# Expert gates ahead of the recurrence scans, and a recurrence output that is copied before it is squared

## The diff under test

On VectorE, in the cycle of p = 4, `gates` now stands behind the last chunk of the forget gate and ahead of the scans and the factors, where it stood behind the factors. On ScalarE its exponential stands after the first of the four exponentials of rank 1 (and the evacuation of k) and not after the last. In `hidden_tokens` the copy of the recurrence output out of PSUM comes first; the two squares with their sums come after it, wait for it, and read the copy in SBUF.

```diff
             def hidden_tokens(q, bank=None):
                 act.wait_ge(s["h_ps"], q + 1)
-                for j in range(2):
-                    src = from_halves()[:, :, j, :] if bank is None else tile2(bank[:, j * 128:(j + 1) * 128])
-                    act.activation(tile2(sq[:, j * 128:(j + 1) * 128]), src, ACT.Square,
-                                   accum_out=ssq[:, j:j + 1]).then_inc(s["ssq_ready"], 1)
                 dst = row_halves(h_tok) if bank is None else h_tok[:, :]
                 src = from_halves() if bank is None else bank[:, 0:T]
                 act.activation(dst, src, ACT.Copy).then_inc(s["htok_ready"], 1)
+                act.wait_ge(s["htok_ready"], q + 1)
+                for j in range(2):
+                    act.activation(sq[:, j * 128:(j + 1) * 128], h_tok[:, j * 128:(j + 1) * 128], ACT.Square,
+                                   accum_out=ssq[:, j:j + 1]).then_inc(s["ssq_ready"], 1)
...
                     k_evac(n + 1, (p + 1) % PAIRS)
+                if q2 is not None and p == 4:
+                    gate_exp(q2)
                 for c in range(1, 4):
                     exp(n, p, 1, c)
...
-                if q2 is not None and p == 4:
-                    gate_exp(q2)
...
                     forget_chunk(q1, 3)
+                if q2 is not None and p == 4:
+                    gates(q2)
+                if q1 is not None and p == 4:
                     scans(q1)
                     stabilized(q1)
                     denominators(q1)
...
                     moments_in(q0)
-                if q2 is not None and p == 4:
-                    gates(q2)
                 if q1 is not None and p == 4:
                     denominator_chunk(q1, 0)
                     denominator_chunk(q1, 1)
```

## The program it belongs to

```python
# x: (16, 256, 128) float32, one layer
x = x + recurrence(layernorm(x))     # gates i, f, o, z = layernorm(x) @ W + b, then per step:
    m_next = maximum(f_t + m, i_t); i_s = exp(i_t - m_next); f_s = exp(f_t + m - m_next)
    c = f_s * c + i_s * tz_t; n = f_s * n + i_s; h = o_t * (c / (n + EPS_N))
    out = out / sqrt(mean(square(out)) + EPS_RMS) * scale
x = x + experts(layernorm(x))
    h = relu(layernorm(x @ rW1.T + rb1) * ln_g + ln_b); probs = softmax(h @ rW2.T + rb2)
    tp, ti = top_k(probs, 2); tp = tp / tp.sum()        # the gates of the two chosen experts
    # 8 experts, each attention with 16 heads of width 8 over 256 tokens; sum of experts, weighted by the gates
```

## Baseline

| | |
|---|---|
| median of 3 runs | 1081.76 us (1080.79 to 1082.24) |
| profiled execution | 1082.55 us, span 1080.5 us |
| mean granted TensorE clock | 0.95 of full |
| busy: TensorE matmul / VectorE / ScalarE / GpSimd | 966.6 / 893.9 / 825.2 / 697.5 us |
| chain that ended last | PE 63%, DVE 18%, ACT 12%, issue 5% |

### Its profile

How to read it: one execution, slowest core, us unless ns; L and a number is a source line. 1 busy time by engine, 2 the same in 40 slices (tenths; PEclk the granted TensorE clock), 3 DMA queues, 4 the chain that set the end, 5 groups by cost and what they waited for, 6 DMA issues and landing times.

```text
span 1080.5 us, 33543 instructions
## 1 busy us (share of the span) xinstructions
PE 966.6 (89%) x12222; PEld 724.4 (67%) x12222; DVE 893.9 (83%) x2195; ACT 825.2 (76%) x2646; POOL 697.5 (65%) x850
## 2 busy tenths in 40 slices
PE   3678989899898998989899898998989899899997
PEld 2456766677666776767677676776766677677775
DVE  6688888989888888888989888888888988887762
ACT  2377969689696977969689696977969689697974
POOL 2156757667575775757668575775757667576765
PEclk8598999999899998989999898999989999999999
DMA  6000000000000000000000000000000000000000
GB/s 193 1 2 2 2 7 0 5 0 0 5 0 5 0 0 5 0 5 0 5 0 0 5 0 5 0 0 5 0 5 0 5 1 2 7 2 7 2 6 7
DMA packets 9503, 7.94 MB, mean 7 GB/s; under 512 B 1896, under 2 KB 8176, under 8 KB 9456
## 3 DMA queue, kind: packets, MB, share of 16 engines
q1 hardware_dynamic: 9024, 7.04, 2.1%
q10 hardware_dynamic: 432, 0.26, 0.1%
HBM read 5.20 MB, written 2.10 MB: 7 GB/s over the span
## 4 chain that ended last, share of the span: by engine, by line
PE 63%; DVE 18%; ACT 12%; issue 5%; POOL 1%; DMA 0%; DVEq 0%; POOLq 0%; ACTq 0%
PE ps_mv L872 20%; PE ps_s L995 17%; PE ps_mv L1025 15%; PE ps_t L1011 10%; ACT prob L414 6%; ACT probT L422 3%; DVE negmax L694 3%; DVE g_e L660 3%; DVE rdn L563 1%; DVE q_m L676 1%; DVE run_m L547 1%; DVE o_m L713 1%; DVE goh L647 1%; DVE gate L657 1%; DVE run_n L548 1%
## 5 line engine op out<-in xcount | busy, mean ns | idle before, releaser
L260 POOL TENSOR_TENSOR prob<-prob,fac 128x512 f32<-128x512 f32 x512 | 518.8, 1044 | 286.7 <-DVE fac L707 286.6
L414 ACT ACTIVATE prob<-ps_s,negmax 128x256 f32<-128x256 f32 x1024 | 479.0, 489 | 129.4 <-DVE negmax L694 129.4
L694 DVE TENSOR_REDUCE negmax<-ps_s 128x2 f32<-128x512 f32 x512 | 330.5, 683 | 39.2 <-PE ps_s L995 37.8
L995 PE MATMUL ps_s<-k_m,q_m 64*128 64x256 f32 x2048 | 282.0, 402 | 65.5 <-DVE xs L717 51.3
L422 ACT ACTIVATE probT<-ps_t 128x1024 f32<-128x1024 f32 x256 | 266.8, 1042 | 66.8 <-PE ps_t L1011 65.5
L995 PEld LDWEIGHTS ps_s<-k_m,q_m 64*128 64x128 f32 x2048 | 182.6, 191 | 119.6 <-issue 82.4
L1025 PE MATMUL ps_mv<-probT,v_m 128*64 128x256 f32 x2048 | 245.4, 382 | 0.2 <-DVE o_m L713 0.2
L414 ACT ACTIVATION_READ_ACCUMULATOR prob<-ps_s,negmax 128x1 f32 x1024 | 227.2, 222 | 0.0
L1025 PEld LDWEIGHTS ps_mv<-probT,v_m 128*64 128x64 f32 x2048 | 150.0, 139 | 76.7 <-issue 7.1
L1011 PEld LDWEIGHTS ps_t<-ident,prob 64*128 64x128 f32 x4096 | 159.8, 141 | 49.3 <-issue 44.3
L1011 PE MATMUL ps_t<-ident,prob 64*128 64x64 f32 x4096 | 182.2, 228 | 1.9 <-ACT probT L422 1.9
(11 more groups left out here) (126 smaller groups left out, 829.2 us busy)
## 6 DMA issues: line engine op xcount, KB each, us to landing
out<-xs SPq DMA_DIRECT2D x16, 128.0 KB, 1.8
xs<-in_x SPq DMA_DIRECT2D x1, 640.0 KB, 9.5
q_w<-in_qW SPq DMA_DIRECT2D x1, 512.0 KB, 4.9
k_w<-in_kW SPq DMA_DIRECT2D x1, 512.0 KB, 5.8
v_w<-in_vW SPq DMA_DIRECT2D x1, 512.0 KB, 6.5
v_b<-in_vb SPq DMA_DIRECT2D x1, 512.0 KB, 7.4
o_w<-in_oW SPq DMA_DIRECT2D x1, 512.0 KB, 7.9
w_gates<-in_W ACTq DMA_DIRECT2D x1, 256.0 KB, 3.3
```

The lines of the kernel that those rows point to most:

```text
L260: pool.tensor_tensor(pr, pr, bc(fac[:, u * 4 + 2 * h:u * 4 + 2 * h + 2], T), ALU.mult).then_inc(s["scaled_ready"], 1)
L414: act.activation(prob[u][:, c * T:(c + 1) * T], ps_s[r][:, c * T:(c + 1) * T], ACT.Exp, bias=negmax[:, u * 4 + c:u * 4 + c + 1], accum_out ...
L694: dve.tensor_reduce(negmax[:, u * 4 + 2 * h:u * 4 + 2 * h + 2], ps_s[r][:, h * 512:(h + 1) * 512].rearrange("p (c k) -> p c k", c=2), AX.X ...
L995: last = pe.matmul(ps_s[r][:, h * 512 + j * T:h * 512 + (j + 1) * T], q_m[p % 2][64 * h:64 * h + 64, r * T + j * 128:r * T + (j + 1) * 128 ...
```

## On the chip

New time over old: 0.9912, so faster.

The changed kernel takes 1071.2 us, the median of six runs (1070.41 to 1076.2), against 1082.38 us before: a ratio of 0.9912 (95% interval 0.9888 to 0.9936). 49 us were forecast, 11 came.

A forecast was written before the change was run, and what follows sets the result against it. The prediction took TensorE to carry the chain of waits in most cycles and VectorE in that of rank 4. 1081.8 us minus 34 (gates) minus 18 (clock) plus 3 (copy first) gave 1033 us, range 1020 to 1053.

The forecast's parts named there:

- The gates run about 2.6 us faster where GpSimd is idle: VectorE, cycle of rank 4: gates ahead of scans and factors take 2.6 us off the path in 13 sequences, 34 us.
- The reason: VectorE shares something with a working GpSimd, so a small product takes 965 ns in the median, 174 ns at its shortest.
- GpSimd's scalings start 1.5 us later, inside its slack: GpSimd, cycle of rank 4: its four scalings would start about 1.5 us later, which its slack would absorb.
- The forecast's way to a slower kernel: Later factors and ScalarE's wait for the logit difference delay the transposes, some 0.5 us a sequence, 1089 us; chance of slower 0.03.
- With the wait cut to 1.4 us the clock probably never falls: TensorE's wait for the residual, cut from 4.00 to 1.4 us, would probably leave its granted clock full.
- if it falls all the same, 1051 us: If TensorE's clock falls despite the shorter wait, the kernel would take about 1051 us.
- The clock is worth 1.4 us a sequence: TensorE after the residual wait: a clock that stays full saves 1.4 us a sequence, 18 us over 13 sequences.
- Copy before squares loses 0.2 us a sequence on ScalarE: At rank 0 ScalarE is the bound and waits for its own copy: about 0.2 us longer per sequence, 3 us lost.

The follow-up runs named there:

- gates alone: The changed kernel with hidden_tokens as before, so only the gates and their exponential are moved: 1077.62 us, ratio 0.9982; again on one chip 1078.48 us, 0.9982.

## Review

### Why the forecast was wrong

The kernel was forecast at 1033 us (1020 to 1053) from 1081.8 and came out at 1071.2, a ratio of 0.9912; on another chip the same change measured 0.9947. The direction was right, the size was not.

**Main cause.** The gates did leave VectorE's path, but TensorE then ran into a second wait, 2.29 us for a small copy at the end of GpSimd's queue, by a way the forecast did not follow. With it the clock still fell in 9 of the 13 sequences. With one copy on GpSimd (g_cur, the transposed gates) put into the middle of the scalings, and all else as in the change, the kernel took 1019.41 us, 52 us less than the change. The same edit on the kernel before was worth 4 us (1076.67 against 1080.72 us).

1. *The gates run about 2.6 us faster where GpSimd is idle.* Right. The product g_e went from a median of 965 ns to 176 ns, the six operations from 4.2 to 1.35 us, and TensorE's wait for the residual from 4.00 to 1.13 us, 2.87 us. The reason holds too. In the change itself a product whose first input is in PSUM took 0.63 us beside GpSimd's scalings and 0.62 us without them before. With the factors placed ahead of the scans, so that the scalings ran beside them, the gates stayed at 175 ns, but the second scan went from 0.67 to 1.47 us and two products from 0.43 to 1.00 and 1.07 us, and the wait was back at 3.32 us (1077.89 us in all). Reciprocals with one tensor input did not change (0.96 us for two). The Trainium skill, page "SBUF — State Buffer", section "SBUF: two separate sides", says that VectorE operations with two inputs in SBUF and GpSimd operations share a port pair that one holds for a whole instruction while the other blocks. The trace agrees: the delayed products take about as long as one scaling (1.04 us).

2. *GpSimd's scalings start 1.5 us later, inside its slack.* This step failed. GpSimd is busy 65% of the span and waits 286 us for factors, but its queue also holds the copy g_cur. The chain is factors, four scalings (4.04 us), o_sum (0.72), g_cur (0.39), ScalarE's g_T (0.38), TensorE's value projection. Counted from the start of the output projection, the scalings began 1.29 us later (3.53 to 4.82 us), the residual came 2.86 us earlier (8.94 to 6.08) and the end of g_cur hardly moved (10.16 to 9.87). So TensorE stood again, for 2.29 us, before the value projection. Before, nobody waited for this copy: ScalarE reached g_T 1.24 us after it had ended. The later start is only part of it: with the scalings at their old place the chain would have been 1.29 us shorter, which by estimate leaves a wait of 1.0 us. The forecast's way to a slower kernel named late factors, but followed them to the transposes, which waited for nothing. With the copy early the wait was 0.30 us: 2.0 us of the 2.87 had been given back.

3. *With the wait cut to 1.4 us the clock probably never falls; if it falls all the same, 1051 us.* The first half was wrong as a consequence of point 2: TensorE stood 1.13 us, worked 1.3 us and stood 2.29 us again. Afterwards the granted clock was 0.50 in 9 of 13 sequences of the profiled execution. With the copy early, so with 1.11 and 0.30 us, it fell in none of the loop. So the guess about a single gap of that size was right; there were two. The figure for a clock that falls was 20 us too low: it still took off the whole 2.6 us of wait in each sequence, of which 0.9 us were left.

4. *The clock is worth 1.4 us a sequence.* Too small. Within one execution of the changed kernel a sequence took 62.40 us without a fall, 64.06 with 3.4 us of low clock and 64.9 with 6.8 us: 1.7 to 2.5 us. A second trace of the change (62.34, 64.0 and 64.9 us) and one of the gates alone (62.17, 63.83 and 64.8 us) show the same steps. The size of the wait fits too: 60.36 us (early copy) and 2.0 us of wait are the 62.4 us without a fall.

5. *Copy before squares loses 0.2 us a sequence on ScalarE.* Right where the clock holds: 62.40 against 62.17 us and 60.36 against 60.19 us in two pairs of traces. Alone on the kernel before it measured a ratio of 1.0001 (0.9991 to 1.0012); the period there was already that of a kernel whose clock falls every time.

**Where the 11.9 us between the two profiled spans lie.** The first residual addition comes 3.65 us earlier (149.27 to 145.62), the twelve periods after it gain 8.93 (776.98 to 768.05 us), the end loses 0.7. In the middle of the change's trace six periods are 64.9 to 65.0 us, no shorter than before: there the clock was low for 6.8 us each time (before, in 7 sequences of 13, in the others for 3.4 us), and the 0.9 us that the waits had still gained don't show. The gain comes almost wholly from the first five periods (6.4 us), in which the clock stays full or falls for 3.4 us, and from the last (2.85 us), in which it stays full. How many such periods there are differs from run to run (1067.95 to 1081.11 us in 12 runs of the same program).

**Left open.** The attempt to hold the clock by filling the gap with repeated transposes came out at 1126.42 us, because the longer loop made TensorE stand still elsewhere; so the clock's price rests on comparing sequences within three traces, not on a run of its own. Whether the copy ahead of the squares has a small advantage where the clock falls (gates alone 0.9982, both parts 0.9947 on one chip) isn't explained. The copy order alone left the time as it was (1.0001) with a higher mean clock.

### What to carry over

When an order change makes an engine later, "it has slack" must be checked for every instruction in its queue, not only for the large ones: list what stands behind the delayed work and who waits for each semaphore of it, small copies that only free a buffer included. If a product with two SBUF inputs takes several times its shortest time, look what GpSimd does at that moment, and count who runs beside it after the move. And near a clock fall count all gaps of TensorE in a row together: here a saved wait was worth little while the clock still fell, and more than its own length once it held (2.0 us of wait removed, 4.5 us gained in a sequence).

### What the runs showed of the hardware

- Where the clock fell in every sequence, the period hardly followed the waits. The loops of five different kernels (before; the change in the middle of its loop; factors ahead of the scans; gates alone; early copy alone) ran at a mean of 64.75 to 64.9 us a sequence, although the waits of this place sum to 4.0 to 4.3, 3.4, 3.3, 3.4 and 3.6 us. With the factors first, eleven periods in a row lay between 64.79 and 64.88 us. In these loops the clock was low for 3.4 or 6.8 us at a time. Where the clock did not fall, periods were 60.2 to 62.4 us and showed each change of 0.2 us. That the falls set the period is a reading of these numbers; no run isolates it.
- The clock did not fall at once: in the kernel before it was still 1.00 for the first 2 us of TensorE's 4.00 us wait for the residual (window 599 to 601 us). The Trainium skill, page "TensorE: Matmul & The Clock Gate", section "What's actually happening", says that the activity windows run free of the kernel. The change's trace fits that: the same two gaps (1.14 and 2.29 us) led to a fall in 9 sequences and to none in 4.
- A scan with two inputs in SBUF suffers beside GpSimd like a product (0.67 to 1.47 us), and GpSimd suffers from it too: its four scalings took 5.20 us instead of 4.04. Beside the six small gate operations they had taken 4.03 us.
- 96 more TensorE instructions in the loop body (48 transposes with their weight loads) brought 100 more instruction packets (131 against 31, 2.15 MB against 0.51), most of them inside the loop, where the shorter body fetched none between 160 and 870 us. With them came about 5 us of standstill in each of 11 passes, 56.6 us in all; the kernel took 1126.42 us, 55 us more than the change. A longer loop is not free even where the engine would have idled.
